# Cross-attention: the split of the row maxima into two bf16 parts moves from VectorE to GpSimd

**Trace summary.** The page is one execution under the profiler, slowest core; times in us unless marked ns, Lnnn a source line. Parts: engine busy times, 40 slices in busy tenths (PEclk is TensorE's granted clock), DMA queues, the critical chain, the costliest instruction groups (busy, mean ns, idle before and its releaser), DMA issues. The chain is left out here.

```text
span 1353.8 us, 21493 instructions
## 1 busy us (share of the span) xinstructions
PE 1113.5 (82%) x6851; PEld 658.1 (49%) x6866; DVE 915.1 (68%) x1840; ACT 663.7 (49%) x1320; POOL 544.8 (40%) x512
## 2 busy tenths in 40 slices
PE   6999999999969999999984577764788883189986
PEld 2564563654644445444542355553365552035455
DVE  3436426335237999999996588994677776887671
ACT  3434425334327888888862355564244433444442
POOL 2313304314144545554530678873444543212110
PEclk9999999999969999999997799997899996589999
DMA  8000000000020000000003000000000000000000
GB/s 331 1 1 0 0 0 0 0 0 0 0 112 6 9 8 4 7 8 8 4 1 123 10 1 0 0 1 0 0 1 1 1 1 16 21 11 24 24 16 16
DMA packets 10613, 26.06 MB, mean 19 GB/s; under 512 B 1856, under 2 KB 5056, under 8 KB 9792
## 3 DMA queue, kind: packets, MB, share of 16 engines
q1 hardware_dynamic: 9984, 21.97, 4.5%
q10 hardware_dynamic: 576, 3.41, 0.6%
HBM read 23.28 MB, written 2.10 MB: 19 GB/s over the span
## 5 line engine op out<-in xcount | busy, mean ns | idle before, releaser
L824 DVE TENSOR_REDUCE b_nmax<-b_sp 128x2 f32<-128x512 f32 x256 | 168.8, 682 | 27.0 <-PE b_sp L593 26.2
L733 ACT ACTIVATE b_pt<-b_tp 128x512 f32<-128x512 f32 x256 | 139.1, 595 | 32.0 <-PE b_tp L605 31.7
L445 DVE TENSOR_TENSOR a_t<-a_proj,a_cosT 128x512 f32<-128x512 f32 x80 | 55.1, 689 | 115.5 <-ACT a_rot L381 115.3
L288 PE MATMUL a_proj<-a_xT,a_wq 128*128 x256 | 118.9, 602 | 0.0
L330 PE MATMUL a_accp<-a_wo,a_og 128*128 128x256 f32 x512 | 118.2, 384 | 0.0
L790 POOL TENSOR_TENSOR b_lo_part<-b_hi,b_xlo_rows 128x512 f32<-128x512 bf16 x64 | 67.3, 1051 | 106.7 <-ACT b_hi L718 106.7
L330 PEld LDWEIGHTS a_accp<-a_wo,a_og 128*128 128x128 f32 x512 | 95.3, 190 | 23.6 <-issue 12.0
L421 POOL TENSOR_TENSOR a_qr<-a_t 128x512 f32<-128x512 f32 x64 | 81.2, 1268 | 61.8 <-DVE a_t L446 61.8
L593 PE MATMUL b_sp<-b_qks 32*128 32x256 bf16 x512 | 85.1, 277 | 8.5 <-DVE b_nmax L824 7.3
L380 ACT COPY a_rot<-a_proj 64x512 f32<-64x512 f32 x80 | 46.6, 583 | 83.7 <-PE a_proj L288 81.5
L797 POOL TENSOR_TENSOR b_qks<-b_lo_part,b_xf 128x512 bf16<-128x512 f32 x64 | 82.0, 1281 | 13.3 <-POOL b_lo_part L790 10.5
(11 more groups left out here) (245 smaller groups left out, 2500.1 us busy)
## 6 DMA issues: line engine op xcount, KB each, us to landing
a_wq<-in_wqT SPq DMA_DIRECT2D x4, 512.0 KB, 8.8
a_wo<-in_woT SPq DMA_DIRECT2D x1, 2048.0 KB, 13.8
X<-in_x SPq DMA_DIRECT2D x1, 2048.0 KB, 21.9
b_cs<-in_ctx SPq DMA_DIRECT2D x16, 128.0 KB, 2.1
a_xT<-in_xT SPq DMA_DIRECT2D x1, 1536.0 KB, 17.7
e_v<-in_ctxT SPq DMA_DIRECT2D x6, 256.0 KB, 2.8
out<-X SPq DMA_DIRECT2D x3, 512.0 KB, 4.2
f_zq_in<-in_zq_in SPq DMA_DIRECT2D x1, 1408.0 KB, 7.1
```

The source lines that it names most:

```text
L288: ins = nc.tensor.matmul(ps[:, :], w[:, kt, e0:e0 + DH], xT[:, kt, ds(i * ST_TOK, ST_TOK)], start=(kt == 0), stop=(kt == KT - 1))
L733: nc.scalar.activation(pt[:, j % 2, hh, :, :].rearrange("p k n -> p (k n)"), tp[hh % 2][:, :], ACT.Exp, scale=float(DC) ** -0.5).then_inc( ...
L824: nc.vector.tensor_reduce(nmax[:, j % 2, n, :], sp_[n % 2][:, :].rearrange("p (q n) -> p q n", q=QT), AX.X, ALU.max, negate=True).then_inc ...
```

**Old kernel.**

| what | value |
|---|---|
| time, median of 3 runs | 1358.27 us (1355.87 to 1358.32) |
| the profiled execution: its own time / span | 1355.37 us / 1353.8 us |
| busy over the span: PE / DVE / ACT / POOL | 1113.5 (82%) / 915.1 (68%) / 663.7 (49%) / 544.8 us (40%) |
| cross-attention: first and last start of `max_rows` on PE | 401.7 and 716.9 us |
| granted clock of TensorE, 440 to 680 us | 1.00 |

**Computes.**

```python
def _L0_xattn_ref(x1, x2, Wq, bq, Wk, bk, Wv, bv):
    H, D_MODEL = 8, 64
    q, k, v = proj(x1t, Wq, bq), proj(x2t, Wk, bk), proj(x2t, Wv, bv)      # B, 8 heads, 256, 8
    scores = jnp.einsum('bhqd,bhkd->bhqk', q, k) / jnp.sqrt(8.0)
    attn = jax.nn.softmax(scores, axis=-1)
    out = jnp.einsum('bhqk,bhkd->bhqd', attn, v)
    ...
x = _layernorm(x + _L0_xattn_ref(x, ctx_2048, ...), axis=-1)
```

**Modification.** The two operations of `split_max` are taken out of VectorE's stream and written into GpSimd's: the split of unit j-3 stands before the stacking of unit j, and before the power step where there is one. The copy to bf16 becomes a multiplication by one. VectorE's first maximum of a unit now waits until GpSimd has split the maxima of two units before, which free its buffer.

```diff
--- before.py
+++ after.py
@@ -552,7 +552,7 @@
         proj_full, xf_ready, hi_ready, stacked = sem("b_proj_full"), sem("b_xf_ready"), sem("b_hi_ready"), sem("b_stacked")
         s_full, maxed, maxw_ready, m_full, qm_ready = (sem("b_" + n) for n in ("s_full", "maxed", "maxw_ready", "m_full", "qm_ready"))
         t_full, exped, pv_full, os_ready = (sem("b_" + n) for n in ("t_full", "exped", "pv_full", "os_ready"))
-        lo_ready = sem("b_lo_ready")
+        lo_ready, split_hi = sem("b_lo_ready"), sem("b_split_hi")
         gathered, out_read, normed = sem("b_gathered"), sem("b_out_read"), sem("b_normed")
         var_ready, rstd_ready, link_sem = sem("b_var_ready"), sem("b_rstd_ready"), sem("b_link")
         block = ctx.enter_context(nc.Block())
@@ -797,8 +797,22 @@
                 nc.gpsimd.tensor_tensor(qks[:, j % 4, :, :], lo_part[:, j % 2, :, :], xf[:, j % 2, :, :], ALU.add)\
                     .then_inc(stacked, 1)
 
+            def split_max(i, j):
+
+                u = i * TURN_UNITS + j
+                pool.wait_ge(maxed, (u + 1) * HALF)
+                wait_past(pool, m_full, u - 1)
+                src = nmax[:, j % 2, :, :].rearrange("p h q -> p q h")
+                dst = maxw[:, j % 2, :, :].rearrange("p q (h r) -> p q h r", r=STRIP)
+                nc.gpsimd.tensor_tensor(dst[:, :, :, ROW_M], src, shared["one"][:, 0:1].rearrange("p (a b) -> p a b", a=1)
+                                        .broadcast_to([P, QT, HALF]), ALU.mult).then_inc(split_hi, 1)
+                pool.wait_ge(split_hi, u + 1)
+                nc.gpsimd.tensor_tensor(dst[:, :, :, ROW_M + 1], src, dst[:, :, :, ROW_M], ALU.subtract).then_inc(maxw_ready, 1)
+
             def turn(i, first=False, last=False):
                 for j in range(TURN_UNITS):
+                    if not first or j >= 3:
+                        split_max(i, j - 3)
                     if j == 7 and not first:
                         rstd_step(nc, pool, var_ready, rstd_ready, i - 1, mv, 2, shared["neg_half"])
                     stack(i, j)
@@ -809,30 +823,24 @@
             with pool.Fori(1, TURNS - 1) as i:
                 turn(i)
             turn(TURNS - 1, last=True)
+            for j in range(TURN_UNITS - 3, TURN_UNITS):
+                split_max(TURNS - 1, j)
             rstd_step(nc, pool, var_ready, rstd_ready, TURNS - 1, mv, 2, shared["neg_half"])
 
         @block.vector
         def _(dve):
             cross.wait(dve)
             dve.wait_ge(consts, 3)
-            LINKS = 8 + 2 * 2 + 2
+            LINKS = 2 * 2 + 2
 
             def max_heads(i, j, n):
 
                 u = i * TURN_UNITS + j
                 dve.wait_ge(s_full, u * HALF + (n + 1))
+                if n == 0:
+                    wait_past(dve, maxw_ready, u - 1)
                 nc.vector.tensor_reduce(nmax[:, j % 2, n, :], sp_[n % 2][:, :].rearrange("p (q n) -> p q n", q=QT),
                                         AX.X, ALU.max, negate=True).then_inc(maxed, 1)
-
-            def split_max(i, j, link):
-
-                u = i * TURN_UNITS + j
-                dve.wait_ge(maxed, (u + 1) * HALF)
-                wait_past(dve, m_full, u - 1)
-                src = nmax[:, j % 2, :, :].rearrange("p h q -> p q h")
-                dst = maxw[:, j % 2, :, :].rearrange("p q (h r) -> p q h r", r=STRIP)
-                link(nc.vector.tensor_copy(dst[:, :, :, ROW_M], src))
-                nc.vector.tensor_tensor(dst[:, :, :, ROW_M + 1], src, dst[:, :, :, ROW_M], ALU.subtract).then_inc(maxw_ready, 1)
 
             def add_max_rows(i, j):
                 u = i * TURN_UNITS + j
@@ -869,8 +877,6 @@
                 t, par, q = i * 2 + (j + 2) // 4 - 2, (j + 2) // 4 % 2, (j - 2) % 4
                 done = not (first and j < 6)
                 quarters = range(4) if drain and j == 2 else (q,)
-                if old1:
-                    split_max(i, j - 1, link)
                 if not drain:
                     max_heads(i, j, 0)
                     max_heads(i, j, 1)
```

**After the run.** Run time went up by 2.1%.

The kernel after takes 1389.14 us (median of 4 runs, 1386.72 to 1392.34), the kernel before 1358.3 us beside it: ratio 1.0213, 95% interval [1.0189, 1.0236]. It is slower, by about 2%. The forecast of 1378 us had the direction, the late split as its mechanism and a range that holds the result, but it was 11 us low and had no term for the clock.

A forecast was written before the change was run, and what follows sets the result against it. The prediction took TensorE to bound the cross-attention, with VectorE close behind. From 1358 us it added 30 for the late split in 7 turns and took off 10 for VectorE's relief: 1378 us, between 1363 and 1394 us.

The forecast's parts named there:

- the late split: Cross-attention, unit 5: its split behind power step, stacking and copy idles TensorE 4.3 us in each of 7 turns, +30 us.
- TensorE bounds this part: Cross-attention: TensorE is the limit, busy 56.98 of 60 us, with VectorE close behind at 57.73 us.
- VectorE's freed time can return little: Cross-attention: 0.97 us a unit leaves VectorE, but TensorE idles only some 0.25 us a unit, so at best 16 us returns.
- the two small operations on GpSimd: The split's two operations on GpSimd, estimated at 0.8 us together with the wait between them.
- the rest gives back 1.4 us a turn: Other cross-attention units: splits wait for a 2.6 us stacking, so little relief shows: 1.4 us a turn, -10 us.
- the kernel might end near 1345 us: Cross-attention: lighter VectorE readies the variance earlier, GpSimd doesn't hold TensorE, each unit saves 0.2 us; chance of faster 0.08.

**Why the prediction was right, and where it was short.**

The main cause of the outcome is order, not load. GpSimd splits the maxima of unit 5 of each turn only after it has waited for a variance, taken a power, stacked unit 7 and copied a tile; TensorE, in order as well, cannot go past the product that needs them. It idles 3.88 us there in six turns, where the kernel before idles 0.40 us, and then works at half clock. One turn grew from 39.48 to 44.43 us, the cross-attention by 28.4 us and the kernel by 31 us (1358.3 to 1389.1 us). With nothing changed but that one split put ahead of the power step the kernel took 1365 us. With the split left on VectorE in the kernel before, but made to wait for the same stacking and copy, it took 1397 us. With GpSimd's power step and copies all behind the splits, and the same operations on it, 1350 us, and the kernel before 1356 us beside it.

**That TensorE bounds this part and VectorE's freed time can return little: right.** VectorE was in fact the busier of the two in the 60 us that the forecast read (57.73 against 56.98 us), yet the variant with the best order is only 0.5% faster than the kernel before. Its turn of eight units is 0.75 us shorter (39.48 to 38.73 us), where two operations that took 0.97 us a unit, 7.8 us a turn, had left VectorE.

**That the fifth split comes late, by 4.3 us a turn: right in kind, too large in size.** It was 3.48 us a turn, and in six turns, not seven: in the last one the kernel before already idles 3.05 us at this place (transposition at 706.70 us), against 4.54 us after. The forecast took 0.8 us for the two small operations on GpSimd; they took 0.54 us from start to end (602.97 to 603.51). The two operations of the stacking also follow each other 0.18 us closer (1.12 us from start to start, 1.30 before). And the variance comes sooner against TensorE's projection, when VectorE has no split ahead of it: the power step began 0.3 us before the projection's end, and at that end in the kernel before.

**That the rest gives back 1.4 us a turn: wrong.** It gave back 0.3 us. The forecast had seen that each split stands behind a stacking of GpSimd, but not that the other copy of the turn would make TensorE wait 0.81 us for the split behind it (at 625.2 us). The relief itself was there, an estimate of 1.1 us a turn, worked out as what is left of the turn's 4.95 us after the waits and the clock; TensorE's waits for row maxima, 5.6 us in 240 us before and none after, are the part of it that a row shows. In the variant with the best order the same account gives 1.0 us: a turn shorter by 0.75 us, though TensorE waits 0.26 us more for splits than in the kernel before (0.90 against 0.64 us).

**The term that was missing: the clock.** The sum had the idle time and no price for what follows it. The granted clock falls from 1.00 to 0.52 behind it, and the work between the late transposition and the next unit's first product takes 4.93 us in place of 3.49. Its two largest blocks of products, 1.07 and 1.08 us before, take 1.94 and 1.72 us. With the split put right behind the power step, where the clock stayed at 1.00, the same stretch took 3.11 us. So the half clock costs 1.82 us in this turn, and 0.38 us of VectorE's relief hides in the difference of 1.44 us. In the first two of the six turns the stretch is 4.42 and 4.47 us, in the other four 4.90 to 4.99 us, 28.6 us in all against 18.7 us at 3.11 us each: 10 us for the half clock. In the seventh the kernel before is at half clock too (5.33 us, and 4.75 us after). Half is the lower of two levels, 1.2 against 2.4 GHz. The Trainium skill, "TensorE: Matmul & The Clock Gate", section "What's actually happening", names these two levels, for a clock that is at the lower one by default and that activity releases; the trace agrees, with 1.00 ahead of the idle time and 0.50 to 0.52 behind. With the split put between the stacking and the copy the idle time fell from 3.88 to 3.32 us, and the kernel gained nothing that could be measured (1390 us): the half clock then covered more of the work (5.19 us in place of 4.93), and a later split came 0.25 us later.

**The misses of the sum, put together.** Forecast: 4.3 - 1.4 = 2.9 us a turn, 20 us in seven turns. Measured in one turn: 3.48 (the wait) + 0.81 (the other copy) - 0.03 (the wait for the split of unit 7, 0.21 in place of 0.24) + 1.82 (the half clock) - 1.13 (the relief, by difference) = 4.95 us. Over the whole cross-attention the growth is 28.4 us and not seven times 4.95 us, as the first two turns lose 4.4 and 4.5 us and the last one next to nothing. The forecast wait was 0.8 us too long and counted once too often, which hid part of the missing clock; so that the total was only 11 us off is in part luck. Of the 33 us in the traces 4.7 us lie behind the cross-attention, in code that is the same, and no run shows that the change caused them.

**That the kernel might end near 1345 us: this was the order's doing.** The case for a faster kernel needed GpSimd not to hold up TensorE. The kernel after didn't meet that condition; the variant that nearly did, with waits of up to 0.46 us left, took 1350 us.

What stays open: how much of the freed VectorE time the best variant could still return. It keeps waits of 0.2 to 0.5 us for a split, and their cost wasn't measured alone. Open too is why one stage behind the cross-attention, the same in every kernel, takes 153 us in some traces and up to 159 us in others; time differences of 5 us between two kernels here can't be put down to their cross-attention without the trace.

**What to carry to other kernels.**

Before an operation on the critical chain goes to an engine with free time, write down that engine's instructions in order around it, and find what it would wait for just ahead of it. 0.46 us of work in the idle time of GpSimd cost 4.9 us a turn, nearly all of it at one place of eight, because a wait for another engine's late result, a stacking and a copy stood before it. The same work left a turn 0.75 us shorter than in the kernel before once the power step and the copies stood behind the splits. Price a stretch of TensorE's idle time with what follows it as well: look at the granted clock and at the length of the same block before and after.

**What the runs showed of the hardware.**

The clock after an idle time isn't a smooth function of its length: idle times of 1.01 and 1.16 us left it at 1.00 in the whole part, 1.49 us cost it in one turn (0.52 behind it, that turn 2.7 us longer) and not in its neighbours, 1.31 us cost it in another turn of the same trace, and 3.32 and 3.88 us cost it in each of the six turns that the traces were read for. Small variants of one order can differ by more than their waits.

The two operations of the split were not worth their mean on VectorE. Their medians were 186 and 195 ns, their means in this part 449 and 523 ns, and single ones reached 1289 ns. Of 104 of them between 440 and 700 us 41 took over 0.25 us. Each of these began behind the start of a stacking or a copy of GpSimd and ended 0.03 to 0.06 us behind its end:

```profile
...
474.34 1.42 POOL L797 TENSOR_TENSOR b_qks<-b_lo_part,b_xf 128x512 bf16<-128x512 f32 x1 [0.26 <-POOL b_lo_part L790]
...
474.51 1.29 DVE L834 CAST b_maxw<-b_nmax 128x8 bf16<-128x8 f32 x1
...
475.83 0.19 DVE L835 TENSOR_TENSOR b_maxw<-b_nmax,b_maxw 128x8 bf16<-128x8 f32 x1
...
```

The cast begins at 474.51, while the stacking runs, and ends at 475.80 with it (475.76); alone it takes 0.18 us. The Trainium skill, "SBUF — State Buffer", section "Who interferes with whom", says that a VectorE cast in a two-port mode, or an operation of it with both inputs in SBUF beside a GpSimd instruction that reads SBUF, contends for a pair of ports that the two engines share, and that in the two-port mode whoever issues first holds the pair for the whole instruction. The rows beside stackings and copies agree. The rows beside the power step don't: there the subtraction, with both inputs in SBUF, kept its 0.20 us (at 623.97, inside the power step of 623.82 to 624.53) in each of the six turns read, and here the measurement decides. Most of the 0.97 us a unit that left VectorE was thus waiting, and on GpSimd, in its own order, the same two took 0.23 us each.
